# Attention with relative keys and sorted experts: one of sixteen relative tiles replaced by two vectors in the score product, and another order of tiles and expert blocks

**Profile.** One profiled execution on the slowest core, in us unless ns is written; L12 is line 12 of the kernel. 1 busy time (PEld: TensorE's weight loads), 2 busy tenths in 40 slices (PEclk: granted clock), 3 DMA queues, 4 the chain that ended last, 5 costly groups with the idle time before them and its releaser, 6 DMA issues.

```text
span 1810.2 us, 34825 instructions
## 1 busy us (share of the span) xinstructions
PE 1538.6 (85%) x12015; PEld 1164.2 (64%) x12086; DVE 1228.8 (68%) x3088; ACT 1050.0 (58%) x2267; POOL 625.1 (35%) x771
## 2 busy tenths in 40 slices
PE   5759630377999999998999899989999999999986
PEld 2324430266988989898989798955555555556553
DVE  6746643261366666666666566768898998989975
ACT  2435332122655555554555455378898988989973
POOL 1343456341210111010111010125355757648566
PEclk9879755698999999999999999999999999999998
DMA  6454328686899999899999988799989999899981
GB/s 219 156 178 163 131 96 256 191 192 212 255 316 357 306 341 377 297 314 393 391 384 313 387 290 276 290 329 319 341 278 353 317 313 349 294 338 320 319 283 47
DMA packets 218319, 510.50 MB, mean 282 GB/s; under 512 B 28480, under 2 KB 76096, under 8 KB 213664
## 3 DMA queue, kind: packets, MB, share of 16 engines
q1 hardware_dynamic: 193568, 411.58, 67.2%
q0 software_dynamic: 23424, 92.49, 14.5%
q10 hardware_dynamic: 1152, 4.19, 0.6%
HBM read 435.11 MB, written 195.82 MB: 349 GB/s over the span
## 4 chain that ended last, share of the span: by engine, by line
PE 58%; DVE 7%; issue 6%; DMA 5%; POOL 3%; ACT 2%; POOLq 0%; DVEq 0%; another core or an unknown queue 0%; ACTq 0%
PE up L1120 12%; PE dn L1132 12%; PE rl L1100 11%; PE pt L1534 11%; PE cx L1547 4%; PE sc L1526 4%; DVE rel_out L1048 3%; DMA rows<-scratch_sorted 2%; DMA scratch_rel<-rel_out 2%; DVE probsT L1429 2%; PE wo_ps L1569 1%; PE wo_ps L1572 1%; ACT square L1025 1%; PE tp L1108 1%; PE recip_rows_ps L1556 1%
## 5 line engine op out<-in xcount | busy, mean ns | idle before, releaser
L1048 DVE TENSOR_TENSOR rel_out<-rl,square 128x1024 f32<-128x1024 f32 x256 | 402.5, 1574 | 233.2 <-PE rl L1100 210.1
L1025 ACT COPY square<-rl 128x1024 f32<-128x1024 f32 x256 | 259.3, 1016 | 276.2 <-DVE rel_out L1048 183.1
L1368 ACT ACTIVATE square<-square,row_least 128x512 f32<-128x512 f32 x512 | 366.2, 719 | 27.5 <-DVE row_least L1421 26.4
L1421 DVE CUSTOM_DVE_ANT_1 square<-sc,square 128x512 f32<-128x512 f32 x512 | 337.4, 686 | 29.7 <-issue 26.9
L1534 PE MATMUL pt<-ident,square 128*128 128x128 f32 x2048 | 317.4, 278 | 23.5 <-DVE probsT L1429 10.2
L1120 PE MATMUL up<-rowsT,w_b 128*128 128x128 f32 x2272 | 310.8, 284 | 8.8 <-DVE rowsT L1054 6.9
L1534 PEld LDWEIGHTS pt<-ident,square 128*128 128x128 f32 x2048 | 243.9, 143 | 96.3 <-DVE probsT L1429 45.6
L1132 PE MATMUL dn<-w_b,hid 128*128 128x256 f32 x1136 | 301.0, 394 | 0.0
L1120 PEld LDWEIGHTS up<-rowsT,w_b 128*128 128x128 f32 x2272 | 277.9, 195 | 10.8 <-DVE rowsT L1054 8.1
L1034 ACT ACTIVATE hid<-up,w_b 128x128 f32<-128x128 f32 x568 | 162.3, 371 | 147.2 <-PE up L1120 147.2
L1132 PEld LDWEIGHTS dn<-w_b,hid 128*128 128x128 f32 x1136 | 200.9, 194 | 17.7
(11 more groups left out here) (199 smaller groups left out, 1714.2 us busy)
## 6 DMA issues: line engine op xcount, KB each, us to landing
scratch_rel<-rel_out SPq DMA_DIRECT2D x256, 512.0 KB, 5.0
square<-scratch_rel SPq DMA_DIRECT2D x256, 512.0 KB
w_b<-in_w POOLq DMA_DIRECT2D x71, 1152.0 KB
w_b<-in_w POOLq DMA_DIRECT2D x71, 1028.0 KB
krows_sb<-scratch_stack SPq DMA_DIRECT2D x128, 192.0 KB, 4.8
krows_sb<-scratch_stack SPq DMA_DIRECT2D x128, 128.0 KB, 4.9
late_by_head<-scratch_parts SPq DMA_DIRECT2D x128, 128.0 KB, 4.4
scratch_parts<-part SPq DMA_DIRECT2D x96, 128.0 KB
```

What stands on the lines that cost most here:

```text
L1025: nc.scalar.copy(dst, src).then_inc(s_kc, 1)
L1048: nc.vector.tensor_tensor(out[n % SRING][:], rl[r][:].rearrange("p a (b s) -> p (a b) s", s=TILE), square(tile)[:, u * UN:(u + 1) * UN], A ...
L1368: nc.scalar.activation(sm[j][:, i], sm[j][:, i], ACT.Exp, bias=least[:, j, i:i + 1], scale=-1.0, accum_out=es[:, g // 2 % 2, i, 2 * j + g ...
L1421: nc.vector.tensor_tensor_reduce(sm[j][:, i].rearrange("p (c s) -> p c s", c=LT), sc[i % 2][:].rearrange("p (c s) -> p c s", c=LT), rq[j][ ...
```

**Timings so far.**

- median of 3 runs: 1797.46 us (1793.77 to 1809.85)
- profiled execution: 1812.29 us, its span 1810.2 us
- busy in the span: PE 1538.6 (85%), DVE 1228.8 (68%), ACT 1050.0 (58%), POOL 625.1 (35%)
- first stage, 200 to 330 us: PE busy 29.0 of 130
- experts with relative units, 600 to 800 us: PE busy 195.8 of 200, DVE 131.6, ACT 110.3, mean DMA share 0.95
- attention, 1400 to 1600 us: PE busy 191.7 of 200, DVE 180.1, ACT 179.6, mean DMA share 0.94
- bytes moved by DMA: 510.5 MB; software queue 92.5 MB

**Computes.**

```python
q, k, v = heads(x @ Wq + bq), heads(x @ Wk + bk), heads(x @ Wv + bv)   # B 8, H 16, S 512, D 16
scores = jnp.einsum('bhqd,bhkd->bhqk', q, k)
dist_idx = pos_l - pos_r + 256 - 1            # the table has 511 rows
pos_emb = dist_emb[dist_idx]                  # an index past the end takes the last row
rel_q = jnp.einsum('bhld,lrd->bhlr', q, pos_emb)
rel_k = jnp.einsum('bhrd,lrd->bhlr', k, pos_emb)
probs = softmax((scores + rel_q + rel_k) / sqrt(D))
out = layernorm((probs @ v) @ Wo + bo + x)
# experts, for each token the two best of eight:
h = silu(flat @ w1[e] + b1[e]);  y = h @ w2[e] + b2[e]
result = x0 + out * silu(res + sum_of_two(weight * y))
```

**Change tried.** The tile of the last 128 queries and the first 128 keys is no longer made, stored or loaded. Its value is a number per query plus a number per key; each is taken from one column of a neighbouring tile (ScalarE and VectorE copy it), split by GpSimd into three bfloat16 parts, stored, and loaded into rows of the queries' and keys' operands that held zeros, with ones opposite them, so that the score product adds it. The place of the tile in the loaded relative rows is filled with zeros once. The tiles run in a serpentine over the keys, so that a turn keeps its key rows, and the ring of key rows has 8 slots instead of 5, four of them in the room of the attention's operands, which GpSimd therefore clears at block 68 instead of 10. Relative units begin at block 8. The even blocks walk through the first half of the sorted blocks and the odd ones through the second half, so that each slot has its own run of experts. The diff leaves out a merged semaphore of the first stage's stores.

```diff
@@ -34,8 +34,9 @@
 TB = 128
 TB_SHIFT = 7
 NBLK = TOPK * B * S // TB + NE - 1
+EVEN = (NBLK + 1) // 2
 SPOTS = 8
-FIRST_REL = 10
+FIRST_REL = 8
 LAST_REL = 68
 REPACKS = (2, 1, 2, 1, 2)
 
@@ -50,7 +51,13 @@
 UNITS = TILE // UN
 PIECE = 16
 PIECES = TILE // PIECE
-KRING = 5
+KRING = 8
+LATE_SLOTS = 4
+FAR = (LT - 1, 0)
+ORDER = [(lt, rt if lt % 2 == 0 else LT - 1 - rt) for lt in range(LT - 1) for rt in range(LT)] + [(LT - 1, rt) for rt in (3, 1, 2)]
+FAR_Q, FAR_K = (LT - 1, 1), (LT - 2, 0)
+FROM, UNTIL = FAR[0] * TILE, (FAR[1] + 1) * TILE
+FAR_ROWS = (slice(3, 16, 4), slice(19, 32, 4))
 SRING = 6
 PITCH = S * S + 1024
 EPS_LN, EPS_ATT = 1e-5, 1e-12
@@ -702,10 +708,10 @@
                 then(nc.vector.tensor_scalar(begun[:], begun[:], float(TB), None, ALU.mult))
                 then(nc.vector.scalar_tensor_tensor(row_f[:], owner_f[:], float(CAP), begun[:], ALU.mult, ALU.add))
                 v.did(nc.vector.tensor_copy(row_of[:], row_f[:]))
-                v.did(nc.vector.memset(fresh_f[:, 0:2], 1.0))
+                v.did(nc.vector.memset(fresh_f[:, 0:1], 1.0))
                 then(nc.vector.tensor_scalar(owner_f[:], owner_f[:], float(NE - 1), None, ALU.min))
                 v.did(nc.vector.tensor_copy(owner[:], owner_f[:]))
-                then(nc.vector.tensor_tensor(fresh_f[:, 2:NBLK], owner_f[:, 2:NBLK], owner_f[:, 0:NBLK - 2], ALU.not_equal))
+                then(nc.vector.tensor_tensor(fresh_f[:, 1:NBLK], owner_f[:, 1:NBLK], owner_f[:, 0:NBLK - 1], ALU.not_equal))
                 v.did(nc.vector.tensor_copy(fresh[:], fresh_f[:]))
                 then(nc.vector.tensor_tensor(shift_f[:], ends[:], blocks[:], ALU.subtract))
                 then(nc.vector.scalar_tensor_tensor(shift_f[:], shift_f[:], float(TB), first_row[:], ALU.mult, ALU.subtract))
@@ -855,8 +861,11 @@
         xT = [sb(f"rowsT{i}", [P, KC, TB]) for i in range(2)]
         hid = sb("hid", [P, FC, TB])
         qst = sb("qrows_sb", [KS, PIECES, PIECE, BH], BF16)
-        kst = [sb(f"krows_sb{i}", [KS, PIECE, BH], BF16) for i in range(KRING)]
+        kst = [sb(f"krows_sb{i}", [KS, PIECE, BH], BF16) for i in range(KRING - LATE_SLOTS)]
         by_head, both = [late[0:KS] for late in keep["late_by_head"]], keep["square"]
+        for late in by_head:
+            room = late[:].rearrange("k h l -> k (h l)").rearrange("k (n x h) -> k n x h", n=LATE_SLOTS // 2, h=BH)
+            kst += [room[:, i] for i in range(LATE_SLOTS // 2)]
         by_row = both[0:KS].bitcast(BF16).rearrange("k a (c h) -> k (a c) h", h=BH)
         out = [sb(f"rel_out{i}", [P, UN, TILE]) for i in range(SRING)]
 
@@ -872,10 +881,23 @@
         s_ql = [sem(f"qrows_loaded{i}") for i in range(PIECES)]
         s_os = [sem(f"rel_stored{i}") for i in range(SRING)]
         s_bh = [sem(f"late_by_head_loaded{i}") for i in range(2)]
+        far = [sb(f"far_{n}", [P, TILE]) for n in "qk"]
+        far_rest = sb("far_rest", [P, TILE])
+        far_part = [sb(f"far_part_{n}", [P, PARTS + 1, TILE], BF16) for n in "qk"]
+        s_ft, s_fp, s_fs = sem("far_taken"), sem("far_steps"), sem("far_stored")
         s_br, s_bs, s_gaps = sem("late_by_row_ready"), sem("late_by_row_stored"), sem("row_gaps_cleared")
 
-        TILES = LT * LT
+        TILES = len(ORDER)
         PER_PIECE = PIECE // UN
+        RUN = [sum(ORDER[i][1] != ORDER[i - 1][1] for i in range(1, tile + 1)) for tile in range(TILES)]
+        LAST_OF = {run: tile for tile, run in enumerate(RUN)}
+        RT_OF = {run: ORDER[tile][1] for tile, run in enumerate(RUN)}
+        LOADS = len(LAST_OF) * PIECES
+        NEW_ROW = [tile == 0 or ORDER[tile][0] != ORDER[tile - 1][0] for tile in range(TILES)]
+
+        def used(x):
+
+            return LAST_OF[x // PIECES] * UNITS + (x % PIECES + 1) * PER_PIECE
 
         def step(n):
 
@@ -915,6 +937,10 @@
 
             eng.wait_ge(s_gaps, 2)
 
+        def far_stored(eng):
+
+            eng.wait_ge(s_fs, 16 * 2)
+
         def products_read(eng):
 
             eng.wait_ge(s_y, NBLK)
@@ -922,10 +948,11 @@
 
         def sync(sp):
             def load_k(x):
-                after(sp, s_kp, (x - KRING + 1) * PER_PIECE)
-                tile, p = x // PIECES, x % PIECES
+                run, p = x // PIECES, x % PIECES
+                if x >= KRING:
+                    sp.wait_ge(s_kp, used(x - KRING))
                 for at, row, n in RUNS[1]:
-                    src = t["stack"][tile % LT].rearrange("q d l h -> (q d) l h")[row:row + n, p * PIECE:(p + 1) * PIECE]
+                    src = t["stack"][RT_OF[run]].rearrange("q d l h -> (q d) l h")[row:row + n, p * PIECE:(p + 1) * PIECE]
                     sp.dma_start(kst[x % KRING][at:at + n], src).then_inc(s_kl[x % KRING], 16)
 
             def load_q(lt, p):
@@ -937,29 +964,39 @@
                 after(sp, s_br, b - 1)
                 src = t["parts"].rearrange("q d h s -> (q d) h s")[:, b * H:(b + 1) * H, 2 * TILE:4 * TILE]
                 sp.dma_start(by_head[b % 2][:], src).then_inc(s_bh[b % 2], 16)
-            sp.wait_ge(keep["stack_stored"], 16 * 2)
-            for x in range(KRING):
-                load_k(x)
-            for p in range(PIECES):
-                load_q(0, p)
+                if b == 2:
+                    sp.wait_ge(keep["stack_stored"], 16 * 2)
+                if 2 <= b < 2 + KRING - LATE_SLOTS:
+                    load_k(b - 2)
             sp.wait_ge(s_br, B)
             for i in range(2):
                 dst = t["stack"][2 + i].rearrange("q d l h -> (q d) l h")
                 sp.dma_start(dst, by_row[:, i * TILE:(i + 1) * TILE]).then_inc(s_bs, 16)
+            x = KRING - LATE_SLOTS
+            while x < KRING:
+                load_k(x)
+                x += 1
+            for p in range(PIECES):
+                load_q(0, p)
             sp.wait_ge(s_bs, 16 * 2)
-            for p in range(PIECES - 1):
-                load_k(p + KRING)
+            while used(x - KRING) < UNITS:
+                load_k(x)
+                x += 1
             for tile in range(TILES):
                 for u in range(UNITS):
                     n = tile * UNITS + u
                     sp.wait_ge(s_qa, n + 1)
-                    at = (tile % LT * LT + tile // LT) * TILE * TILE + u * UN * TILE
+                    at = (ORDER[tile][1] * LT + ORDER[tile][0]) * TILE * TILE + u * UN * TILE
                     sp.dma_start(t["rel"][:, at:at + UN * TILE], out[n % SRING][:].rearrange("p u s -> p (u s)")).then_inc(s_os[n % SRING], 16)
-                    x = ((tile + 1) * UNITS + u) // PER_PIECE - 1 + KRING
-                    if u % PER_PIECE == 0 and x < TILES * PIECES:
+                    while x < LOADS and used(x - KRING) <= (tile + 1) * UNITS + u:
                         load_k(x)
-                    if tile % LT == LT - 1 and tile + 1 < TILES and u % PER_PIECE == PER_PIECE - 1:
-                        load_q(tile // LT + 1, u // PER_PIECE)
+                        x += 1
+                    if tile + 1 < TILES and NEW_ROW[tile + 1] and u % PER_PIECE == PER_PIECE - 1:
+                        load_q(ORDER[tile + 1][0], u // PER_PIECE)
+            sp.wait_ge(s_fp, 2 * 5)
+            for i in range(2):
+                sp.dma_start(t["far"][i].rearrange("q h l -> h q l"), far_part[i][:]).then_inc(s_fs, 16)
+            far_stored(sp)
             rel_stored(sp)
 
         def gpsimd(pool):
@@ -973,16 +1010,35 @@
             def load_second(jb, slot, e1):
                 pool.dma_start(second[slot][:], t["w2"][bass.ds(e1, 1)].rearrange("o p f -> p (o f)"), cond=is_fresh(jb)).then_inc(s_w2[slot], 16)
 
+            def part_of(jb):
+
+                return jb // 2 + jb % 2 * EVEN
+
             def is_fresh(jb):
                 if jb < 2:
                     return None
-                return pool.value_load(fresh[0:1, bass.ds(jb, 1)], min_val=0, max_val=1)
+                return pool.value_load(fresh[0:1, bass.ds(part_of(jb), 1)], min_val=0, max_val=1)
 
             def owner_of(jb):
-                return pool.value_load(owner[0:1, bass.ds(jb, 1)], min_val=0, max_val=NE - 1)
+                return pool.value_load(owner[0:1, bass.ds(part_of(jb), 1)], min_val=0, max_val=NE - 1)
 
             def row_at(jb):
-                return pool.value_load(row_of[0:1, bass.ds(jb, 1)], min_val=0, max_val=ROWS - TB)
+                return pool.value_load(row_of[0:1, bass.ds(part_of(jb), 1)], min_val=0, max_val=ROWS - TB)
+
+            def split_far():
+                step = Steps(pool, s_fp, 0, at=0)
+                pool.wait_ge(s_ft, 2 * UNITS)
+                for i in range(2):
+                    part = far_part[i]
+                    step.did(nc.gpsimd.memset(part[:, PARTS], 0.0))
+                    step.did(nc.gpsimd.tensor_copy(part[:, 0], far[i][:]))
+                    step.settle()
+                    step.did(nc.gpsimd.tensor_tensor(far_rest[:], far[i][:], part[:, 0], ALU.subtract))
+                    step.settle()
```

(55 more changed lines are left out.)

**Outcome.** New time over old: 1.0042, so close to no change.

The changed kernel takes 1810.41 us (median of 34 runs, 1805.48 to 1818.81) against 1803.91 us before (34 runs): ratio 1.0042, 95% interval 1.003 to 1.0053. It is slower by less than half a per cent. The profiled executions, one each, do not show that small difference (spans of 1808.1 and 1810.2 us; the one of the kernel before, 1812.3 us, is among the slowest of its 34 runs, 1793.77 to 1812.81), but they show large parts that cancel.

What follows compares the result with a forecast made beforehand. TensorE was taken to bound the expert stage until about 1188 us, and to be 95% busy in attention. The sum was 1797 - 23 - 10 + 21 = 1785 us, range 1766 to 1803.

Steps and rivals of the forecast that it cites:

- fewer relative products: Expert stage: 32 units of 512 removed at 0.45 us, 14 us, plus part of TensorE's 22 us of waits; 23 us gained.
- the seam: From last expert block to attention's first score: ones filled late and small loads delay the first score; 21 us lost.
- the one on attention: Attention: matmul count stays and TensorE is 95% busy, so a sixteenth less to read gives nothing.
- The early wait: Wait of 17.2 us for rows: weights loaded about half as often should shrink it; 10 us gained.

**Why the prediction was wrong.**

It forecast 1785 us (1766 to 1803), by a gain of 23 us from fewer relative products, one of 10 us from fewer weight loads, and a loss of 21 us at the seam, with attention unchanged. Measured were 1810.41 us, against 1803.91 before.

**The main cause: attention's loads.** The step that failed is the one on attention: the prediction counted it as bound by TensorE, busy 95%, so that a sixteenth less to read would change nothing. It looked at the bytes and not at the shape of the transfers. The change leaves out the missing tile by loading the first key tile of each head's relative rows over 96 partitions instead of 128. With that edit alone put into the kernel before, it takes 1832.6 us, ratio 1.0144; with two loads as uneven, but over all 128 partitions, 1801.7 us, ratio 0.9997; and the changed kernel with even loads over 128 partitions takes 1778.44 us, ratio 0.9845, 32 us less than with its own. In the steady part of attention a busy DMA engine moved 17.5 GB/s with the load over 96 partitions and 21.3 GB/s in the kernel before. Before, the DMA engines were busy for 0.94 of the time there, which leaves little room for packets that take about a fifth longer: loads of relative rows, absent from the chain's main lines before, are 6.9% of it from 1200 to 1700 us, and attention grew from 621.7 to 648.3 us. In all eight profiled kernels it goes by this load: 615 to 622 us in the four that have it over 128 partitions, 640 to 651 us in the four that have it over 96.

That it is the partitions and neither the sizes nor the missing bytes is shown by 192 KB a head taken from 128 partitions in packets of 1.5 KB: ratio 1.0021. It is not the small load's own packets alone that are slow: 4 KB packets of the queries' and keys' rows, in loads that the change leaves alone, took a median of 206 ns from 1400 to 1600 us where they took 166 before (mean 213 and 195). How 96 partitions slow the others is not shown, as the trace does not tell which engine wrote what, and no other number of partitions was tried.

**The expert stage was mis-sized, in the kernel's favour.** The prediction took 14 us for 32 units (of eight relative products each) at 0.45 us and 9 us of waits, 23 in all. The stage from the eighth block's output to the last became 42.7 us shorter. Most of the missed part is the spacing: 512 units over 58 blocks of eight spots put two units into about every tenth spot, 480 over 60 blocks put exactly one everywhere. With the 480 units squeezed into 54 blocks, so two in about every ninth spot, the stage is 24.6 us longer again and the kernel takes 1832.91 us, ratio 1.02. Two other kernels with the changed kernel's spacing had 709 us for the stage where it had 704.2, so even spacing is worth some 20 to 25 us; most of it is TensorE's idle time, 5.1 us in the changed kernel, 21.6 us with the units squeezed and 22.6 us before. The waits for buffers that the profile names, 22 us before and 4 after, are nearly as much.

The other 18 us, by which the stage with squeezed units is still shorter than before, are not taken apart. They hold the dropped units, forecast at 14 us, and whatever the other orders of tiles and weights gave. The kernel before has two blocks of 19.4 and 20.6 us, from 814.9 and from 989.3 us, where most take 10 to 14. Two experts' weights each were loaded around these (803 to 826 and 978 to 1001 us) next to rows of the queries' side, the DMA share was 1.02, and TensorE waited 3.5 and 4.7 us for a buffer. The changed kernel has blocks of 16.8 and 15.6 us at the end of its units, but none over 12.2 us in the 58 before them.

```profile
814.92 0.41 DVE L1075 TENSOR_TENSOR yo<-dn,w_b 128x256 f32<-128x256 f32 x1
834.36 0.41 DVE L1075 TENSOR_TENSOR yo<-dn,w_b 128x256 f32<-128x256 f32 x1
...
827.62 1.03 PE L1100 MATMUL rl<-tabq,qrows_sb 96*128 96x128 bf16 x8 [3.48 <-DVE rel_out L1048]
...
816.00:834.00 18.00, 14.27 (x134) 12.56 (x132) 7.02 (x7) 6.31 (x13) 1.66 (x4) 0.91 1.02 387
```

**The early wait was not behind weight loads.** The prediction took a wait of 17.2 us for rows at 418 us to be behind weights, which would be loaded half as often, and counted 10 us. They are loaded about half as often: by the packets of the software queue 9 experts' weights come in where it was 16, 15.6 MB less. But in the kernel before no packet of a weight load started between 355 and 447 us. What kept the DMA engines busy were 39 loads of key and query rows and then two stores of the stack of rows, issued by SyncE between 382 and 403 us; the packets of these stores, 32 KB each, started from 411 to 432 us. The weight loads of GpSimd around the wait show 0.04 us each, as skipped ones do; others take about 0.5.

```profile
382.47 7.91 SPq L929 DMA_DIRECT2D krows_sb<-scratch_stack  x15
390.42 11.38 SPq L934 DMA_DIRECT2D qrows_sb<-scratch_stack  x24
401.85 0.89 SPq L948 DMA_DIRECT2D scratch_stack<-square  x2
...
415.31 0.04 POOL L974 DMA_DIRECT2D w_b<-in_w  x1 [10.52 <-issue]
```

The change moved these loads later, and rows were waited for 21.1 us at 402 and 13.8 us at 441. The eighth block's output came at 440.5 us before and 437.2 after. Three other profiled kernels with the early stage as it was before had 432.9, 432.9 and 439.5, three with the changed one 434.1, 440.6 and 438.7, so none of the 10 us shows. The weights' order by itself was not tried, and what it gave later, in the expert stage, stays open.

**The seam was right.** Forecast were some 20 us between the last block and the first score, 21 us lost; the pause was 18.4 us (1.1 before), 17 lost, by the chain that was named: ones filled behind the last store, then 14 small loads issued, then the relative rows. With the ones filled in block 68, two blocks before the last, the kernel takes 1800.19 us, ratio 0.997, and 8.7 us of pause are left, since the ring of key rows keeps the operands' rooms until that block.

The sum of the profiles: -3 (early blocks) - 43 (experts) + 17 (seam) + 27 (attention) is -2 us; the medians of 34 runs differ by +6.5, since the profiled execution of the kernel before took 8 us more than its median. Had attention's loads stayed even, the forecast of 1785 us would have been close, as that kernel takes 1778 us, but partly by luck: the expert stage gave 20 us more than its 23, the early stage 7 less than its 10, and the 1797 us it started from, the median of three runs, became 1804 with 34.

**What to carry to other kernels.**

When a change trims a transfer, look at its shape before its bytes: a load over three quarters of the partitions lowered what a busy DMA engine moves by 15 to 18% here, while three quarters of each row did so by 2%. With a DMA share of 0.94, attention seemed bound by TensorE and had a second limit right behind it. And interleaved work costs by its spacing as well as by its amount: one unit in every spot was worth 20 to 25 us here, where dropping a sixteenth of the units gave 18 us at most with all else that changed in the stage.

**What the runs showed of the hardware that was not expected.**

- One load in two with 96 instead of 128 partitions, 20% of the relative bytes, lowered what a busy engine moves from 21.3 to 18.2 GB/s over the whole hardware queue of attention. The rival shape with the same bytes on 128 partitions stayed at 20.8. Packets of other loads on the queue slowed too: the 4 KB ones from a median of 166 ns to 194 ns, and to 206 ns in the changed kernel.
- Loads of 256 KB and 768 KB in place of two of 512 KB made no difference (ratio 0.9997).
- Each of the 14 small loads at the seam, into every fourth or eighth partition, took SyncE's queue 0.6 to 0.8 us to issue, so they held back the first large one by 9.6 us, more than the data took to land after it (5.5 us from its issue to the first score, 1154.3 to 1159.8).
